# Selective-scan stage: dx*B kept in PSUM and scanned one half of the channels at a time, B cast one state ahead

### What is the reference?

```python
dbc = jnp.einsum('bli,ei->ble', xc, x_proj_w)
delta = softplus(dbc[..., :1] @ dt_w.T + dt_b)
B_mat, C_mat = dbc[..., 1:1 + d_state], dbc[..., 1 + d_state:]
dA = jnp.exp(delta[..., None] * A[None, None])
x_c = (delta * xc)[..., None] * B_mat[:, :, None, :]
_, h = lax.associative_scan(_scan_combine, (dA, x_c), axis=1)   # h[t] = dA[t]*h[t-1] + x_c[t]
y = jnp.einsum('blis,bls->bli', h, C_mat)
y = y + xc * D_param
y = y * jax.nn.silu(z)
y = _layernorm(y, ln_g, ln_b)
return jnp.einsum('bli,di->bld', y, out_w)
```

### Which lines change?

`bx` in SBUF goes. B of a state is cast twice, once into each of the two banks of `bank_b`, and each bank now belongs to one half of the channels. VectorE multiplies each half in place in its bank, and scans each half by itself with the bank as the second input. A cast into a bank waits for the scan that read it, so B is cast one state ahead, in two matmuls; C is still cast two ahead, in a function of its own ahead of B. The table `WHEN` has other places for most of the pieces beside the scan.

```diff
--- before.py
+++ after.py
@@ -361,9 +361,8 @@
         delta = [sb(f"delta{i}", [P, HALVES, T]) for i in range(2)]
         dx = [sb(f"dx{i}", [P, HALVES, T]) for i in range(2)]
 
-        DEEP, CAST_AHEAD, AHEAD, LAG = 4, 2, 2, 2
+        DEEP, CAST_AHEAD, AHEAD, LAG = 4, 1, 2, 2
         dA = [sb(f"dA{i}", [P, HALVES, T]) for i in range(DEEP)]
-        bx = [sb(f"bx{i}", [P, HALVES, T]) for i in range(2)]
         hs = [sb(f"hs{i}", [P, HALVES, T]) for i in range(DEEP)]
         cs = [sb(f"cs{i}", [P, T]) for i in range(DEEP)]
         hc = [sb(f"hc{i}", [P, HALVES, T]) for i in range(DEEP)]
@@ -463,17 +462,14 @@
 
 
         WHEN = {
-
-            "mean1": 0, "center1": 2, "sq1": 5, "var1": 4, "rsqrt1_scalar": 7, "rsqrt1_vector": 9,
-            "norm1": 8, "x_in": 10, "silu": 12, "z_in": 11, "dbc": 15, "b_c_high": 16, "b_c_rest": 20,
-            "dt": 18, "b_c_mid": 21, "b_c_low": 29, "dt_abs": 20, "dt_exp": 20, "dt_rec": 20, "dt_s": 22,
-            "dt_squares": 22, "series1": 27, "series2": 28, "delta": 29, "dx": 27,
-
-            "sum_up": 4, "gate": 3, "mean2": 6, "center2": 8, "sq2": 9, "var2": 9, "rsqrt2_scalar": 10,
-            "rsqrt2_vector": 10, "norm2": 10, "out_proj": 11, "residual": 14, "mean3": 12, "center3": 15,
-            "sq3": 13, "var3": 13, "rsqrt3_scalar": 14, "rsqrt3_vector": 19, "norm3": 17, "logits": 17,
-            "x_high": 23, "x_low": 30, "top": 21, "exp": 18, "probs": 22, "exp_again": 20, "drop1": 24,
-            "drop2": 24, "drop3": 25, "weights": 26, "comb_flip": 23, "comb_high": 28, "comb_low": 31,
+            "mean1": 0, "center1": 3, "sq1": 3, "var1": 3, "rsqrt1_scalar": 9, "rsqrt1_vector": 11, "norm1": 7, "x_in": 12,
+            "silu": 15, "z_in": 12, "dbc": 15, "b_c_high": 16, "b_c_rest": 19, "dt": 20, "b_c_mid": 22, "b_c_low": 29,
+            "dt_abs": 20, "dt_exp": 20, "dt_rec": 23, "dt_s": 24, "dt_squares": 24, "series1": 27, "series2": 28, "delta": 29,
+            "dx": 28, "sum_up": 4, "gate": 1, "mean2": 5, "center2": 7, "sq2": 9, "var2": 9, "rsqrt2_scalar": 10,
+            "rsqrt2_vector": 12, "norm2": 12, "out_proj": 13, "residual": 15, "mean3": 16, "center3": 19, "sq3": 18, "var3": 20,
+            "rsqrt3_scalar": 20, "rsqrt3_vector": 22, "norm3": 22, "logits": 24, "x_high": 26, "x_low": 31, "top": 25, "exp": 24,
+            "probs": 26, "exp_again": 25, "drop1": 27, "drop2": 28, "drop3": 28, "weights": 28, "comb_flip": 30, "comb_high": 30,
+            "comb_low": 31,
         }
 
 
@@ -627,7 +623,7 @@
             q = parity(b)
             b = turn(b)
             eng.wait_ge(ev["delta_ready"], done(b))
-            eng.wait_ge(ev["bx_ready"], done(NS * (b - 1) - 1))
+            eng.wait_ge(ev["bx_ready"], done(2 * NS * (b - 1) - 1))
             eng.tensor_tensor(dx[q][:], delta[q][:], xc[q][:], ALU.mult).then_inc(ev["dx_ready"], 1)
 
         def make_gate(eng, b):
@@ -673,9 +669,16 @@
             q, n = parity(b), NS * turn(b) + s
             if s == 0:
                 pe.wait_ge(ev["bc_ready"], done(turn(b)))
-            pe.wait_ge(ev["bx_ready"], done(n - 2))
-            pe.matmul(bank_b[s % 2][:, 0:T], pick[:, s:s + 1].broadcast_to([P, P]), bc[q][:], start=True, stop=True
-                      ).then_inc(ev["b_cast"], 1)
+            for h in range(HALVES):
+                pe.wait_ge(ev["scan_done"], done(2 * n + h - 2))
+                pe.matmul(bank_b[h][:, 0:T], pick[:, s:s + 1].broadcast_to([P, P]), bc[q][:], start=True, stop=True
+                          ).then_inc(ev["b_cast"], 1)
+
+        def cast_c(pe, b, s):
+
+            q, n = parity(b), NS * turn(b) + s
+            if s == 0:
+                pe.wait_ge(ev["bc_ready"], done(turn(b)))
             pe.wait_ge(ev["c_copied"], done(n - 1))
             pe.matmul(bank_c[:, 0:T], pick[:, NS + s:NS + s + 1].broadcast_to([P, P]), bc[q][:], start=True, stop=True
                       ).then_inc(ev["c_cast"], 1)
@@ -694,11 +697,15 @@
                 pe.sem_inc(ev["ysum_ready"], 1)
 
         def scan_tensor(pe, b, s, following, previous, beside):
+            if s + AHEAD < NS:
+                cast_c(pe, b, s + AHEAD)
+            elif following:
+                cast_c(pe, following, s + AHEAD - NS)
+            beside(0)
             if s + CAST_AHEAD < NS:
                 cast_states(pe, b, s + CAST_AHEAD)
             elif following:
                 cast_states(pe, following, s + CAST_AHEAD - NS)
-            beside(0)
             if s >= LAG:
                 sum_states(pe, b, s - LAG)
             elif previous:
@@ -710,7 +717,7 @@
             q, n = parity(b), NS * turn(b) + s
             if s == 0:
                 act.wait_ge(ev["delta_ready"], done(turn(b)))
-            act.wait_ge(ev["scan_done"], done(n - DEEP))
+            act.wait_ge(ev["scan_done"], done(2 * (n - DEEP) + 1))
             for h in range(HALVES):
                 last = act.activation(dA[s % DEEP][:, h, 1:T], delta[q][:, h, 1:T], ACT.Exp, scale=a_neg[:, h, s:s + 1])
             last.then_inc(ev["dA_ready"], 1)
@@ -738,23 +745,22 @@
             q, n = parity(b), NS * turn(b) + s
             if s == 0:
                 dve.wait_ge(ev["dx_ready"], done(turn(b)))
-            dve.wait_ge(ev["b_cast"], done(n))
-            dve.tensor_tensor(bx[s % 2][:], dx[q][:], over_halves(bank_b[s % 2][:, 0:T]), ALU.mult).then_inc(ev["bx_ready"], 1)
+            for h in range(HALVES):
+                dve.wait_ge(ev["b_cast"], done(2 * n + h))
+                dve.tensor_tensor(bank_b[h][:, 0:T], dx[q][:, h, :], bank_b[h][:, 0:T], ALU.mult).then_inc(ev["bx_ready"], 1)
             beside(0)
-            dve.wait_ge(ev["bx_ready"], done(n))
             dve.wait_ge(ev["dA_ready"], done(n))
             dve.wait_ge(ev["hc_ready"], done(n - DEEP))
-
-            dve.tensor_tensor_scan(hs[s % DEEP][:].rearrange("p h t -> p (h t)"),
-                                   dA[s % DEEP][:].rearrange("p h t -> p (h t)"),
-                                   bx[s % 2][:].rearrange("p h t -> p (h t)"), 0.0, ALU.mult, ALU.add
-                                   ).then_inc(ev["scan_done"], 1)
+            for h in range(HALVES):
+                dve.wait_ge(ev["bx_ready"], done(2 * n + h))
+                dve.tensor_tensor_scan(hs[s % DEEP][:, h, :], dA[s % DEEP][:, h, :], bank_b[h][:, 0:T], 0.0,
+                                       ALU.mult, ALU.add).then_inc(ev["scan_done"], 1)
             beside(1)
 
         def scan_gpsimd(pool, b, s, following, previous, beside):
             n = NS * turn(b) + s
             beside(0)
-            pool.wait_ge(ev["scan_done"], done(n))
+            pool.wait_ge(ev["scan_done"], done(2 * n + 1))
             pool.wait_ge(ev["c_copied"], done(n))
             pool.wait_ge(ev["summed"], done(n - DEEP))
             pool.tensor_tensor(hc[s % DEEP][:], hs[s % DEEP][:], over_halves(cs[s % DEEP][:]), ALU.mult
@@ -954,6 +960,8 @@
             if scan_stage is scan_tensor:
                 for s in range(CAST_AHEAD):
                     cast_states(eng, (0, 0), s)
+                for s in range(AHEAD):
+                    cast_c(eng, (0, 0), s)
             if scan_stage is scan_scalar:
                 copy_c(eng, (0, 0), 0)
                 for s in range(AHEAD):
```

### What does the profiler show before the change?

How to read it: one execution, slowest core, us unless ns; L and a number is a source line. 1 busy time by engine, 2 the same in 40 slices (tenths; PEclk the granted TensorE clock), 3 DMA queues, 4 the chain that set the end, 5 groups by cost and what they waited for, 6 DMA issues and landing times.

```text
span 1723.5 us, 29674 instructions
## 1 busy us (share of the span) xinstructions
PE 1476.2 (86%) x7613; PEld 866.9 (50%) x7613; DVE 1210.4 (70%) x1467; ACT 1292.9 (75%) x2283; POOL 984.4 (57%) x583
## 2 busy tenths in 40 slices
PE   7478687776868563788999999999999999999998
PEld 4234343443434331444566666666666666666665
DVE  1399999899999984799756555655656556555654
ACT  2575556656556432788899899999999999999897
POOL 0078565565646650466666666666566666666665
PEclk9688898898878885899999999999999999999999
DMA  3000000000000000333100000000000000000000
GB/s 82 0 1 1 0 1 1 0 0 1 0 0 0 0 1 10 113 99 110 37 6 0 1 4 0 4 0 0 4 0 0 4 0 0 4 0 0 6 1 5
DMA packets 20912, 21.45 MB, mean 12 GB/s; under 512 B 3716, under 2 KB 18678, under 8 KB 20854
## 3 DMA queue, kind: packets, MB, share of 16 engines
q1 hardware_dynamic: 20854, 20.78, 3.9%
HBM read 19.26 MB, written 1.52 MB: 12 GB/s over the span
## 4 chain that ended last, share of the span: by engine, by line
PE 52%; issue 4%; POOL 3%; ACT 1%; DMA 0%; DVE 0%; POOLq 0%; ACTq 0%; DVEq 0%; SPq 0%
PE y L1185 9%; PE y L1186 9%; PE y L1187 9%; PE up L1177 9%; PE up L1176 9%; PE up L1175 9%; POOL m_lo L1301 3%; PE cast L1167 1%; ACT m_hi L1241 0%; DMA stage<-in_L_ffn_w_dram 0%; ACT g L1235 0%; PE turned L1201 0%; PE y L1193 0%; DVE w_lo L1280 0%; POOLq L1096 0%
## 5 line engine op out<-in xcount | busy, mean ns | idle before, releaser
L1301 POOL TENSOR_TENSOR m_lo<-m,m_hi 128x742 f16<-128x742 f32 x384 | 633.2, 1650 | 398.2 <-ACT m_hi L1241 397.2
L1295 DVE TENSOR_TENSOR m<-g,cast 128x742 f32<-128x742 f32 x512 | 474.5, 927 | 361.1 <-ACT g L1235 346.8
L1235 ACT ACTIVATE g<-up,b_T 128x371 f32<-128x371 f32 x1024 | 536.0, 570 | 97.5 <-PE up L1177 95.1
L1241 ACT CAST m_hi<-m 128x742 f16<-128x742 f32 x512 | 411.0, 803 | 4.9 <-DVE m L1295 4.4
L1185 PE MATMUL y<-m_hi,w_hi 128*128 128x371 f16 x1024 | 331.5, 324 | 25.6 <-POOL m_lo L1301 20.8
L760 POOL TENSOR_TENSOR hc<-hs,cs 128x742 f32<-128x742 f32 x128 | 267.0, 2096 | 139.8 <-DVE hs L748 138.0
L1175 PE MATMUL up<-x_hi,w_hi 128*128 (+1 forms) x1024 | 332.5, 325 | 0.0
L1177 PE MATMUL up<-x_hi,w_lo 128*128 (+1 forms) x1024 | 332.1, 324 | 0.0
L1176 PE MATMUL up<-x_lo,w_hi 128*128 (+1 forms) x1024 | 332.0, 324 | 0.0
L1187 PE MATMUL y<-m_hi,w_lo 128*128 128x371 f16 x1024 | 330.8, 323 | 0.0
L1186 PE MATMUL y<-m_lo,w_hi 128*128 128x371 f16 x1024 | 329.8, 322 | 0.0
(11 more groups left out here) (188 smaller groups left out, 1341.9 us busy)
## 6 DMA issues: line engine op xcount, KB each, us to landing
stage<-in_L_ffn_w_dram SPq DMA_DIRECT2D x32, 512.0 KB, 3.8
out_dram<-o_rows SPq DMA_DIRECT2D x8, 128.0 KB
rows<-in_x_dram SPq DMA_DIRECT2D x1, 704.0 KB, 7.8
rows<-in_x_dram SPq DMA_DIRECT2D x1, 512.0 KB, 6.0
out_dram<-o_rows SPq DMA_DIRECT2D x8, 57.5 KB
wrow<-in_L_tok_W_dram SPq DMA_DIRECT2D x1, 320.0 KB, 3.2
rows<-in_x_dram SPq DMA_DIRECT2D x1, 256.0 KB, 3.4
in_rows<-in_L_attn_in_proj_w_dram SPq DMA_DIRECT2D x1, 256.0 KB
```

The lines of the kernel that those rows point to most:

```text
L1235: act.activation(g[j % 2][:, h, :], up_bank[j % 2][h][:, 0:T], ACT.Gelu, scale=1 / (XSCALE * WSCALE), bias=b1_T[:, bass.ds(BLOCKS * grp + ...
L1241: act.copy(m_hi[j % BUFS][:], m[j % BUFS][:]).then_inc(hi_ready, 1)
L1295: dve.tensor_tensor(m[j % BUFS][:], g[j % 2][:], cast[u][:, 0:T].unsqueeze(1).broadcast_to([P, HALVES, T]), ALU.mult).then_inc(m_ready, 1)
L1301: eng.tensor_tensor(m_lo[j % BUFS][:], m[j % BUFS][:], m_hi[j % BUFS][:], ALU.subtract).then_inc(lo_ready[LO_ON[j]], 1)
```

### How fast was the old version?

| What | us |
|---|---|
| time, median of 3 (lowest to highest) | 1727.25 (1726.45 to 1728.23) |
| span of the profiled execution | 1723.5 |
| VectorE busy, whole span | 1210.4 (70%) |
| TensorE matmul busy, whole span | 1476.2 (86%) |
| ScalarE busy, whole span | 1292.9 (75%) |
| GpSimd busy, whole span | 984.4 (57%) |
| first and last start of a scan | 85.4, 636.5 |

### Faster or slower?

The kernel now needs 0.6% more time.

The kernel after takes 1737.8 us (median of 4 runs, 1734.74 to 1738.1) and the kernel before 1726.85 us beside it: a ratio of 1.006, 95% interval 1.0048 to 1.0072. It is slower by about 11 us. The forecast was 1710 us.

What follows compares the result with a forecast made beforehand. The prediction took VectorE to bound the scan stage. From 1727 us it took 52 us for shorter scans, added 22 us for the second multiply and 13 us for new waits: 1710 us, range 1686 to 1736.

Steps and rivals of the forecast that it cites:

- VectorE bounds the scan stage, and the experts behind it only move: Scan stage: VectorE, busy 120.31 of 130 us mid-stage, passes gains or losses to the stage's end; experts behind move unchanged.
- The scans gain 52 us, since an input in PSUM escapes GpSimd: VectorE's scans: two half scans of about 0.87 us replace a 2150 ns mean, saving 0.41 us per step, 52 us.
- The second multiply costs 22 us: VectorE's multiply per step: two of about 0.53 us replace one of 0.89 us, 0.17 us more, 22 us in all.
- New waits cost 13 us, 0.1 us per step: Scan stage: waits from the second half's cast and TensorE's extra cast, put at 0.1 us per step, 13 us.
- TensorE and VectorE in lock step: Rival, scan stage: each late cast holds VectorE 0.4 us per step, 51 us against 30 gained, for 1748 us.
- "Slower": Whole kernel: the outcome that the change makes it slower, beyond the band of 0.2%; chance 0.26.

### Why was the prediction wrong?

The main cause of the measured slowdown is the lost look-ahead of B's cast, the TensorE matmul that spreads B over the partitions into PSUM. Each of the two banks now belongs to one half of the channels and is held until its scan has read it, so B can be cast one state ahead only, and a long piece of TensorE's other work that stands before the cast, with the waits in it, now stops VectorE. The numbers that show it: with the changed kernel's own table of places (`WHEN`), four banks and the cast two ahead took 1720.29 us, less than the 1727 us before the change, and two banks and the cast one ahead 1740.81 us, both with the use of C left out and both halves of y summed in one bank, which frees the two banks and by itself moved the changed kernel from 1737.8 us by 3 us only. With the old table, three of its pieces moved, the same step took the time from 1807.49 to 1701.04 us; here the C and y parts were left out of the four-bank kernel alone.

TensorE's granted clock differed too in the second pair, 0.82 of full speed in the stage of the 1807.49 us kernel and 0.91 in that of the 1701.04 us one, and no run here takes its part out; in the first pair it was 0.86 with two banks and 0.90 with four. It mattered little between two four-bank kernels that differ in the three moved pieces: 0.86 and 0.91, 1702.35 and 1701.04 us.

- **VectorE bounds the scan stage, and the experts behind it only move.** Right before the change: it worked 516.89 of 552.80 us from the first scan to the last. After it, it works 469.98 of 556.20 us: waits had taken up all that its work gave back. Even with the look-ahead restored, what VectorE gains does not all reach the end of the stage: with four banks and the old table its work was 49.4 us less than before the change, but the stage only 25.6 us shorter, mostly since its wait for ScalarE's inverse square root grew from 1.5 to 20.6 us. The rest of the program grew by 2.9 us on each side of the stage, which no run here explains.
- **The scans gain 52 us, since an input in PSUM escapes GpSimd.** Right in mechanism and size. They went from 275.2 to 222.0 us, 53.2 us less, and lie between 887 and 926 ns each, where a whole one before took 1687 to 3131 ns. With the scans split but both inputs left in SBUF they took 308.5 us, up to 2424 ns each, and the kernel 1747.58 us. The fit to the last us has some luck in it: a half scan took 908 ns and not the 0.87 us assumed, and two in a row overlap a little (a pair took 1.73 us). GpSimd's product gained as well, from 2096 to 1658 ns, but splitting the scans in SBUF alone brought it to 1715 ns, so that is not the mark of PSUM. In the trace before, the 23 scans that ran beside no GpSimd instruction took 1.70 us at most, and every longer one ran beside one. The Trainium skill, page "SBUF — State Buffer", section "SBUF: two separate sides", says that VectorE and GpSimd share a port pair as an exclusive lock, and that a VectorE operation with two SBUF inputs takes it against a GpSimd operation that reads SBUF. These scans agree with that: beside GpSimd they took up to 3131 ns with two SBUF inputs and 926 ns at most with one.
- **The second multiply costs 22 us.** It cost 13.5 us (116.2 to 129.7 us), as two short instructions in a row overlap a little: a pair took 1.00 us on the timeline, at 541 ns each. A further 7.2 us of VectorE's work went outside scans and multiplies, which the sum had at nothing.
- **New waits cost 13 us, 0.1 us per step.** This is the step that failed. VectorE stood still 50.3 us more in the stage (86.2 for 35.9 us), 0.39 us per step, against 46.9 us less work. The prediction priced the handover of the bank, a cast of 0.33 us, and took the slack of TensorE from its mean busy time. The waits are of another kind. Those for the cast grew by 24.2 us (13.8 to 38.0 us), and seven of the 27, of 3.1 to 5.3 us each, make 24.1 us: in each the cast stands in TensorE's order behind the two projections for the next sequence, 5.4 us of matmuls in the one looked at, in which TensorE itself waits only 0.71 us for ScalarE. The wait for the logits themselves grew by 18.1 us (3.9 to 22.0 us). The prediction's rival, TensorE and VectorE in lock step with each late cast holding VectorE 0.4 us per step, for 1748 us, had the size of the waits nearly right, but this is partly luck: it put all of it on the cast, step by step. "Slower" was given a chance of 0.26.
- **The new table of places was left out of the sum.** It was read as a detail of the change and given no term. It is a large one, with either sign. In the kernel before, the new table alone cost 22 us (1749.23 us), and with four banks 18 us (1720.29 against 1702.35 us). With two banks and the cast one ahead it saved 70 us against the old table with three of its pieces moved (1807.49 to 1737.8 us), and VectorE's waits for the cast were 38.0 us in place of 135.6 us. Single pieces of the timeline suggest how: the new table moves TensorE's pieces to where their inputs are ready, so that the cast behind them is held less; no run shows that by itself. The price is that VectorE asks for some results just as they are issued (22.0 us of waits for the logits in place of 3.9 us). So about 35 us of the loss, from 1702.35 to 1737.8 us, is the lost look-ahead with the best table that was tried for each side, and this is more than the 25 us that the product in PSUM gains where the look-ahead is kept (1727 to 1702.35 us).

Why a lead of one state is so dear was not taken apart to the end. In the four-bank kernels too a bank is held until its scan ends, and B's cast stands behind the other work of its step; so these two do not make the loss without the short lead, and one more state of lead undoes it. In the kernel before, the cast stood ahead of that work. A kernel with two banks and the cast ahead of the other work of the step wasn't tried.

### What carries over to other kernels?

Putting a product back in the bank that it was read from saves an SBUF input and its contention with GpSimd, but it lengthens the life of the bank; count first how many states ahead the producer can still run. When that falls to one, don't price the handover by its length or by the producer's mean busy time: look in the producer's order for the longest stretch of work and waits that stands ahead of the hand-over. The places of the other work are not a small detail when the depth changes: here the new table was worth between 22 us lost and 70 us saved, so the gain of one part is best judged with a table made for it. And work taken off the busiest engine does not all come back as time: here about half did even with the look-ahead kept.

### What did the runs show of the hardware that was not expected?

- A VectorE scan of 371 columns with one input in PSUM took 887 to 926 ns in all 256 instructions, of which 136 ran beside a GpSimd instruction. The same scan with both inputs in SBUF took 897 ns at the shortest and 2424 ns at the longest.
- Splitting the scans with both inputs in SBUF moved the stretching from GpSimd to VectorE: 256 half scans took 308.5 us in all and 128 whole ones 275.2 us, while GpSimd's products fell from 267.0 to 219.5 us. Two of the shortest halves (2 x 897 ns) are only 0.11 us above the shortest whole one (1687 ns), at most 14 us over 128 states. At least 19 of the 33 us are stretching.
- The multiply of 371 columns in place in PSUM took 541 ns, about the 0.53 us of an operation on VectorE that reads PSUM and writes SBUF.
